# Graph attention over edges: four message columns on VectorE, none on ScalarE, and one signal for the messages

## The chip, the cores and the metric

The kernel runs on one core of a Trainium2 chip. The metric is the device time of one execution in microseconds. A core has TensorE (PE; its weight loads are shown as PEld), VectorE (DVE), ScalarE (ACT), GpSimd (POOL) and SyncE (SP), each with its own stream of instructions; they meet through semaphores. A name such as DVEq is an engine's sequencer, which runs register arithmetic, branches and semaphore steps.

## What is computed

The program runs four layers on 6250 nodes of 256 numbers: graph attention, a mixture of experts, a graph sum and a second mixture of experts. The change touches the first of them only. Cut to that:

```python
def _L0_gnn_ref(feat, src, dst, W, attn_src, attn_dst, pos_attn_src, pos_attn_dst):
    ft = (content @ W).reshape(N, H, D)              # H = 4 heads of D = 64
    ...
    e = (s_src + p_src)[src] + (s_dst + p_dst)[dst]
    e = jax.nn.leaky_relu(e, negative_slope=0.2)
    emax = jax.ops.segment_max(e, dst, num_segments=N)
    ex = jnp.exp(e - emax[dst])
    denom = jax.ops.segment_sum(ex, dst, num_segments=N)
    a = ex / denom[dst]
    msg = ft[src] * a[:, :, None]
    out = jax.ops.segment_sum(msg, dst, num_segments=N)
```

There are 200000 edges, sorted by destination.

## The kernel before

The edges are cut into 196 chunks of 1024: 128 partitions by 8 columns (K = 8), in two halves of four columns (HK = 4). The nodes are cut into 49 blocks of 128. Since the edges are sorted, a chunk meets one block of destinations, or two, or more; `load_span` (L542 to L546) reads the first and the last of them from a small table in memory, and every engine loops over the same pairs of chunk and block. The work of the stage is in `attend_bounded`, written as one stream per engine, whose order is the order of the code; nothing else schedules it.

**GpSimd**, `gather_rows` (L556 to L569): for each chunk eight indirect gathers, one for each column, bring the source rows (256 features and 4 scores) into `rows[u]`, one of four buffers (NR = 4). Before a chunk it waits for `idx_ready` (ScalarE has copied the indices) and `rows_free` (VectorE has finished with the buffer four chunks back).

**ScalarE** (L719 to L749): for each chunk it waits for the gathers, copies the indices of the chunk four ahead (L573) and computes exponentials of the scores into `ab` (L734, L735). For each pair it copies the transposed one-hot matrices (L741), and then, in each half, multiplies the last of the four columns (KV = 3) by its weights, head by head (L746), and signals `last_msg_ready`.

**TensorE** (L752 to L790): for each pair it transposes the eight one-hot matrices (L769), multiplies them with the block's factors (L775), and then adds the messages of all eight columns into `accp` with one matmul per column (L787). These eight matmuls appear as 16 records; the text calls them a burst. The first column of a half waits for `msg_ready`, the fourth for `last_msg_ready`.

**VectorE** (L793 to L860): for each pair it finds the local destination (L824), writes the two halves of the one-hot matrix (L829; there are two sets of these, taken in turn by chunk, so that two pairs of one chunk use the same set and wait for `main_done`), adds the burst of the pair before to the block's sum (L814), and then in each half sums the factors (L839), makes the pair of candidate weights (L842), takes their maximum into the message tile (L846) and into PSUM (L847), and multiplies three of the four columns of the gathered rows by them (L849). A message row holds four heads of 64 products and one weight, 65 words each. After the last pair of a chunk it waits for both message signals and frees the buffer:

```python
dve.wait_ge(msg_ready, after(dve.snap(r) * 2))
alone(c, dve)
dve.wait_ge(last_msg_ready, after(dve.snap(r) * 2))
dve.sem_inc(rows_free, 1)
```

`alone` (L143 to L146) is an increment of a semaphore that nobody waits for: it makes the wait ahead of it an instruction of its own. SyncE copies lists of edge units during the stage; its instructions are not changed.

Of the kernel before, what the change touches and what calls it, by code (L numbers as in the profile page):

```python
# [8 lines left out]
ALU = mybir.AluOpType  # L9
ACT = mybir.ActivationFunctionType  # L10
# [3 lines left out]
P = 128  # L14
# [47 lines left out]
def after(n):  # L62

    return n + 1
# [84 lines left out]
def spread(ap, shape):  # L149

    return ap.broadcast_to(shape)
# [382 lines left out]
def unless_wide(c, eng):  # L534
    return eng.If_eq(width(c, eng), 0)
# [122 lines left out]
def attend_bounded(c, tab, src_units, src_runs):  # L658
# [4 lines left out]
    nc, z = c.nc, c.z  # L663
    c.phase = "attend_bounded"
    T, K, HK, NR, H, HD, D, A = z.T, z.K, z.HK, z.NR, z.H, z.HD, z.D, z.A
    KV = HK - 1
    with ExitStack() as ctx:
        s = lambda n: c.sem(ctx, n)
        rows = [c.sb(ctx, f"rows{u}", [P, K, D + H]) for u in range(NR)]
# [6 lines left out]
        msg = [c.sb(ctx, f"msg{h}", [P, HK, H, A]) for h in range(2)]  # L676
# [5 lines left out]
        weight = c.ps(ctx, "weight", [P, 2, HK, H])  # L682
        gathered = [[g] for g in c.gathered]
        names = ("idx_ready", "rows_free", "ab_ready", "dve_step", "onehot_ready", "turned", "oht_ready", "fe_ready",
                 "w_ready", "msg_ready", "last_msg_ready", "main_done", "acc_added", "final_step", "nodes_ready")
        (idx_ready, rows_free, ab_ready, dve_step, onehot_ready, turned, oht_ready, fe_ready,
         w_ready, msg_ready, last_msg_ready, main_done, acc_added, final_step, nodes_ready) = (s(n) for n in names)
        run_st = s("run_st")
        block = c.block(ctx)

# [27 lines left out]
        @block.scalar  # L718
        def _(act):  # L719
            with unless_wide(c, act):  # L720
                for u in range(NR):
                    copy_indices(c, act, u, idx, u).then_inc(idx_ready, 1)
                r = act.alloc_register(f"{c.phase}_pairs")
                act.reg_mov(r, 0)
                with act.Fori(0, z.NB // NR) as i:
                    for u in range(NR):
                        sc = NR * i + u

                        act.wait_ge(gathered[u][0], (i + 1) * 16 * K)
                        alone(c, act)  # L730
                        copy_indices(c, act, sc + NR, idx, u).then_inc(idx_ready, 1)
                        lo, hi = load_span(act, c, sc)

                        act.activation(ab[u][:, :, 0, :], rows[u][:, :, D:], ACT.Exp, bias=c.less_top[:, 0:1])  # L734
                        act.activation(ab[u][:, :, 1, :], rows[u][:, :, D:], ACT.Exp, bias=c.less_top[:, 1:2],  # L735
                                       scale=NEG_SLOPE).then_inc(ab_ready, 1)
                        with act.Fori(lo, hi) as b:
                            t = act.snap(r)
                            for h in range(2):
                                act.wait_ge(turned, after(2 * t + h + 1))  # L740
                                act.activation(oht[h][:, :], tp[h][:, :], ACT.Copy).then_inc(oht_ready, 1)  # L741

                            for h in range(2):
                                act.wait_ge(w_ready, after(8 * t + 4 * h + 3))
                                for n in range(H):
                                    last = act.activation(msg[h][:, KV, n, 0:HD], rows[u][:, h * HK + KV, n * HD:(n + 1) * HD],  # L746
                                                          ACT.Copy, scale=msg[h][:, KV, n, HD:])
                                last.then_inc(last_msg_ready, 1)
                            act.reg_add(r, r, 1)  # L749

        @block.tensor
        def _(pe):  # L752
            with unless_wide(c, pe):

                pe.sem_inc(main_done, 2)
                r = pe.alloc_register(f"{c.phase}_pairs")
                pe.reg_mov(r, 0)
                with pe.Fori(0, z.NB // NR) as i:
                    for u in range(NR):
                        lo, hi = load_span(pe, c, NR * i + u)  # L760
                        with pe.Fori(lo, hi) as b:
                            t = pe.snap(r)


                            for h in range(2):
                                pe.wait_ge(onehot_ready, after(2 * t + h + 1))
                                for k in range(HK):
                                    bits = oh[u % 2][h][:, k, :].bitcast(BF16).rearrange("p (d w) -> p d w", w=2)[:, :, 1]
                                    last = pe.transpose(tp[h][:, k * P:(k + 1) * P], bits, c.ident_b[:, :])  # L769
                                last.then_inc(turned, 1)  # L770

                            for h in range(2):
                                pe.wait_ge(oht_ready, after(2 * t + h + 1))
                                for k in range(HK):
                                    last = pe.matmul(fe[h][:, k, :, :].rearrange("p n f -> p (n f)"), oht[h][:, k * P:(k + 1) * P],  # L775
                                                     c.factors[:, ds(b, 1), :, :].rearrange("p a n f -> p (a n f)"),
                                                     start=True, stop=True)
                                last.then_inc(fe_ready, 1)

                            pe.wait_ge(acc_added, after(t))  # L780
                            for h in range(2):
                                for k in range(HK):
                                    if k == 0:
                                        pe.wait_ge(msg_ready, after(2 * t + h + 1))
                                    if k == KV:
                                        pe.wait_ge(last_msg_ready, after(2 * t + h + 1))
                                    last = pe.matmul(accp[:, 0:H * A], oh[u % 2][h][:, k, :], msg[h][:, k, :, :].rearrange("p h a -> p (h a)"),  # L787
                                                     start=(h == 0 and k == 0), stop=(h == 1 and k == HK - 1))
                                last.then_inc(main_done, 1)
                            pe.reg_add(r, r, 1)  # L790

        @block.vector
        def _(dve):  # L793
            with unless_wide(c, dve):
# [8 lines left out]
                r = dve.alloc_register(f"{c.phase}_pairs")  # L803
# [12 lines left out]
                with dve.Fori(0, z.NB // NR) as i:  # L816
                    for u in range(NR):
                        sc = NR * i + u
                        lo, hi = load_span(dve, c, sc)
                        with dve.Fori(lo, hi) as b:  # L820
                            t = dve.snap(r)
# [15 lines left out]
                            for h in range(2):  # L837
                                dve.wait_ge(fe_ready, after(2 * t + h + 1))
                                dve.tensor_reduce(factor[h][:, :, :], fe[h][:, :, :, :].rearrange("p k n f -> p k f n"),  # L839
                                                  AX.X, ALU.add).then_inc(w_ready, 1)  # L840
                                dve.wait_ge(w_ready, after(8 * t + 4 * h + 1))
                                dve.tensor_tensor(pair[h][:, :, :, :].rearrange("p k n h -> p k (n h)"),  # L842
                                                  ab[u][:, h * HK:(h + 1) * HK, :, :].rearrange("p k n h -> p k (n h)"),
                                                  factor[h][:, :, :], ALU.mult).then_inc(w_ready, 1)
                                dve.wait_ge(w_ready, after(8 * t + 4 * h + 2))
                                dve.tensor_tensor(msg[h][:, :, :, HD], pair[h][:, :, 0, :], pair[h][:, :, 1, :], ALU.max).then_inc(w_ready, 1)  # L846
                                dve.tensor_tensor(weight[:, h, :, :], pair[h][:, :, 0, :], pair[h][:, :, 1, :], ALU.max).then_inc(w_ready, 1)  # L847
                                dve.wait_ge(w_ready, after(8 * t + 4 * h + 4))
                                dve.tensor_tensor(msg[h][:, 0:KV, :, 0:HD],  # L849
                                                  rows[u][:, h * HK:h * HK + KV, 0:D].rearrange("p k (h d) -> p k h d", h=H),  # L850
                                                  spread(weight[:, h, 0:KV, :].unsqueeze(3), [P, KV, H, HD]), ALU.mult).then_inc(msg_ready, 1)
                            dve.reg_add(r, r, 1)
                            dve.reg_mov(used[u % 2], r)
                            dve.reg_mov(last_b, b)

                        dve.wait_ge(msg_ready, after(dve.snap(r) * 2))
                        alone(c, dve)
                        dve.wait_ge(last_msg_ready, after(dve.snap(r) * 2))
                        dve.sem_inc(rows_free, 1)
                dve.wait_ge(main_done, after(dve.snap(r) * 2 + 2))  # L860
                fin = Chain(dve, final_step)
# [1477 lines left out]
```

## Time and profile before

| | |
|---|---|
| median of 3 runs | 5461.42 us (5456.31 to 5464.3) |
| profiled execution | 5458.94 us |
| its span | 5457.2 us |
| mean granted TensorE clock | 0.876 |
| busy: PE, DVE, ACT, POOL | 3932.0, 2287.5, 1628.3, 3434.5 us |

The span runs from the first to the last instruction. Busy times are over all stages. Windows and timelines count in microseconds from the start of the span. L12 is line 12 of the kernel. A granted clock of 1.00 is 2.4 GHz, 0.50 is 1.2 GHz. "issue" as a releaser means that the engine waited for nothing that the profile shows, so for its own sequencer or a register value.

### The profile page before, as it was taken

The page shows a single profiled execution, that of the slowest core. Times are in us where ns is not written, and L with a number is a line of the kernel's source. Part 1 is how long each engine was busy: PE and PEld are TensorE (multiplying, and loading weights), DVE is VectorE, ACT ScalarE, POOL GpSimd, SP SyncE. Part 2 cuts the span into 40 slices and gives each one's busy share as a digit, 9 for nine tenths or more (in the row PEclk, how much of TensorE's full clock was granted, in tenths as well). Part 3 has the DMA queues.
Part 4 walks back from the last instruction along what each step waited for, and adds up shares of the span by engine and source line. Part 5 has one row for each costly group of instructions (what it writes and reads, how often), then busy time and mean ns, then how long its engine had stood idle before and what let it go on. Part 6 is the DMA issues. An engine that isn't in the chain of part 4 may idle for free. (4 is left out here: it accounts for less than half of the span.)

```text
span 5457.2 us, 86592 instructions
## 1 busy us (share of the span) xinstructions
PE 3932.0 (72%) x17861; PEld 2626.5 (48%) x17951; DVE 2287.5 (42%) x5853; ACT 1628.3 (30%) x4163; POOL 3434.5 (63%) x3577
## 2 busy tenths in 40 slices
PE   3466667667666666743899537999898987886867
PEld 2354555555555555532566414555555544453434
DVE  3455555666666666665222512333232322222211
ACT  1133444444444444443232501222121211120112
POOL 0277777777666666616222167777777777777774
PEclk8678888898988889865999778999999998897978
DMA  2244443333333333313322665555555555555553
GB/s 81 66 109 108 108 108 106 106 106 106 96 94 93 93 89 90 87 25 112 102 91 85 208 205 158 161 161 160 161 157 160 160 161 161 155 162 158 159 159 107
DMA packets 372892, 678.44 MB, mean 124 GB/s; under 512 B 157982, under 2 KB 225677, under 8 KB 372711
## 3 DMA queue, kind: packets, MB, share of 16 engines
q0 software_dynamic: 201152, 594.94, 39.0%
q1 hardware_dynamic: 136046, 50.25, 3.7%
q10 hardware_dynamic: 35641, 32.63, 1.9%
q8 instruction: 23, 0.38, 0.0%
q14 instruction: 30, 0.25, 0.0%
HBM read 616.23 MB, written 62.24 MB: 124 GB/s over the span
## 5 line engine op out<-in xcount | busy, mean ns | idle before, releaser
L1832 POOL DMA_INDIRECT sums_and_experts_rows<-rows_sums,sums_and_experts_idx x1760 | 1719.4, 977 | 590.1 <-issue 562.3
L567 POOL DMA_INDIRECT attend_bounded_rows<-rows_attention,attend_bounded_idx x1568 | 1483.7, 946 | 836.2 <-issue 608.6
L787 PE MATMUL attend_bounded_accp<-attend_bounded_msg,attend_bounded_oh 128*128 128x260 f32 x3904 | 1152.9, 460 | 346.5 <-DVE attend_bounded_msg L849 346.5
L787 PEld LDWEIGHTS attend_bounded_accp<-attend_bounded_msg,attend_bounded_oh 128*128 128x128 f32 x3904 | 887.8, 233 | 536.0 <-issue 363.4
L1881 PE MATMUL sums_and_experts_accp<-sums_and_experts_rows,sums_and_experts_oh 128*128 x1709 | 658.1, 423 | 341.3 <-SPq L1848 280.3
L2020 ACT ACTIVATE sums_and_experts_hid<-sums_and_experts_up,all_aff 128x512 f32<-128x512 f32 (+1 forms) x416 | 311.3, 752 | 1058.3 <-PE sums_and_experts_up L1922 563.3
L746 ACT ACTIVATE attend_bounded_msg<-attend_bounded_rows,attend_bounded_msg 128x64 f32<-128x64 f32 x1952 | 519.2, 337 | 287.6 <-DVE attend_bounded_msg L846 282.6
L1882 PE MATMUL sums_and_experts_accp<-sums_and_experts_rows,sums_and_experts_oh 128*128 x1752 | 525.3, 300 | 75.0 <-SPq L1848 72.9
L1881 PEld LDWEIGHTS sums_and_experts_accp<-sums_and_experts_rows,sums_and_experts_oh 128*128 x1752 | 183.6, 105 | 704.1 <-issue 572.5
L849 DVE TENSOR_TENSOR attend_bounded_msg<-attend_bounded_rows,attend_bounded_weight 128x768 f32<-128x768 f32 x488 | 465.4, 954 | 16.9
L741 ACT ACTIVATE attend_bounded_oht<-attend_bounded_tp 128x512 bf16<-128x512 bf16 x488 | 280.7, 594 | 613.6 <-PE attend_bounded_tp L769 608.1
L2119 DVE TENSOR_TENSOR sums_and_experts_oh<-sums_and_experts_nodes,all_dst_all 128x512 f32 x438 | 303.4, 693 | 223.2 <-PE sums_and_experts_accp L1882 154.1
L2130 DVE COPY sums_and_experts_both<-sums_and_experts_accp 128x256 f32<-128x256 f32 x49 | 20.8, 424 | 885.7 <-PE sums_and_experts_accp L1889 885.7
L829 DVE TENSOR_TENSOR attend_bounded_oh<-attend_bounded_nodes,attend_bounded_dl 128x512 f32<-128x512 f32 x488 | 318.8, 687 | 144.4 <-PE attend_bounded_accp L787 116.2
L1950 PE MATMUL sums_and_experts_yp<-sums_and_experts_wos,sums_and_experts_hid 128*128 128x256 f32 x1568 | 363.2, 385 | 15.9 <-ACT sums_and_experts_hid L2020 11.7
L1922 PE MATMUL sums_and_experts_up<-sums_and_experts_xt,sums_and_experts_w1s 128*128 128x512 f32 (+1 forms) x832 | 362.7, 579 | 11.1 <-ACT sums_and_experts_xt L2029 11.1
L1933 PE MATMUL sums_and_experts_up<-sums_and_experts_hid,sums_and_experts_w2s 128*128 128x512 f32 (+1 forms) x832 | 354.8, 569 | 0.2 <-ACT sums_and_experts_hid L2020 0.2
L1950 PEld LDWEIGHTS sums_and_experts_yp<-sums_and_experts_wos,sums_and_experts_hid 128*128 128x128 f32 x1568 | 297.9, 192 | 96.8 <-issue 47.7
L769 PE MATMUL attend_bounded_tp<-all_ident_b,attend_bounded_oh 128*128 128x128 bf16 x1952 | 187.9, 222 | 191.8 <-DVE attend_bounded_oh L829 189.7
L1440 POOL DMA_INDIRECT results<-experts_gelu_y,experts_gelu_to x108 | 104.4, 966 | 323.4 <-DVE experts_gelu_y L1562 323.4
L2193 DVE SCALAR_TENSOR_TENSOR all_res<-sums_and_experts_yp,sums_and_experts_gates,all_res 128x256 f32 (+1 forms) x392 | 170.1, 479 | 310.0 <-PE sums_and_experts_yp L1950 308.6
L769 PEld LDWEIGHTS attend_bounded_tp<-all_ident_b,attend_bounded_oh 128*128 128x128 bf16 x1952 | 121.0, 98 | 292.2 <-DVE attend_bounded_oh L829 271.6
(261 smaller groups left out, 3890.8 us busy)
## 6 DMA issues: line engine op xcount, KB each, us to landing
sums_and_experts_rows<-rows_sums,sums_and_experts_idx POOLq DMA_INDIRECT x1760, 3.1
attend_bounded_rows<-rows_attention,attend_bounded_idx POOLq DMA_INDIRECT x1568
experts_gelu_rows<-slot_rows SPq DMA_DIRECT2D x28, 516.0 KB, 3.8
collect_y<-results POOLq DMA_DIRECT2D x14, 896.0 KB, 7.3
rows_sums<-collect_thirds SPq DMA_DIRECT2D x7, 1344.0 KB, 5.2
src_runs<-src_units SPq DMA_DIRECT2D x438, 2.0 KB
sums_and_experts_own<-turned_rows ACTq DMA_DIRECT2D x53, 128.0 KB, 2.9
rows_attention<-project_rows SPq DMA_DIRECT2D x7, 910.0 KB, 4.2
```

What stands on the lines that cost most here:

```text
L567: pool.indirect_dma_start(rows[u][:, k, :], None, tab, bass.IndirectOffsetOnAxis(ap=idx[u][:, k:k + 1], axis=0)).then_inc(gathered[u][k * ...
L746: last = act.activation(msg[h][:, KV, n, 0:HD], rows[u][:, h * HK + KV, n * HD:(n + 1) * HD], ACT.Copy, scale=msg[h][:, KV, n, HD:])
L787: last = pe.matmul(accp[:, 0:H * A], oh[u % 2][h][:, k, :], msg[h][:, k, :, :].rearrange("p h a -> p (h a)"), start=(h == 0 and k == 0), s ...
L829: dve.tensor_tensor(oh[u % 2][h][:, :, :], spread(nodes[:, :].unsqueeze(1), [P, HK, P]), spread(dl[u % 2][:, h * HK:(h + 1) * HK].unsqueez ...
L849: dve.tensor_tensor(msg[h][:, 0:KV, :, 0:HD], rows[u][:, h * HK:h * HK + KV, 0:D].rearrange("p k (h d) -> p k h d", h=H), spread(weight[:, ...
L1832: pool.indirect_dma_start(rows[k][:, u, :], None, tab, bass.IndirectOffsetOnAxis(ap=idx[:, u, k:k + 1], axis=0)).then_inc(gathered[u], 16)
L1881: pe.matmul(acc[:, :], mine, rows[k][:, ds(slot, 1), 0:2 * D].rearrange("p a d -> p (a d)"), start=False, stop=False)
L1882: last = pe.matmul(acc[:, 0:D], mine, rows[k][:, ds(slot, 1), 2 * D:].rearrange("p a d -> p (a d)"), start=False, stop=False)
L1922: last = pe.matmul(up[hc][:, 0:n], w1s[:, e, k, hc * P:(hc + 1) * P], xt[:, k, 0:n], start=(k == 0), stop=(k == KC - 1))
L1933: last = pe.matmul(up[2 + hc][:, 0:n], w2s[:, e, k, hc * P:(hc + 1) * P], hid[0][:, k, 0:n], start=(k == 0), stop=(k == KC - 1))
L1950: last = pe.matmul(yp[j // 2][:, (j % 2) * D:(j % 2 + 1) * D], hid[1][:, hc, j * P:(j + 1) * P], wos[:, e, hc, :], start=(hc == 0), stop=( ...
L2020: act.activation(hid[layer][:, hc, 0:n], up[2 * layer + hc][:, 0:n], ACT.Relu, scale=c.aff[:, layer, 0, e * HC + hc:e * HC + hc + 1], bias ...
```

## The change

In each half VectorE multiplies all four columns (HK in place of KV); ScalarE's four activations are gone, and so is the signal `last_msg_ready` with its three waits, one on TensorE, one on VectorE, and ScalarE's wait for the weights.

```diff
-    KV = HK - 1
...
@@ scalar
-                            for h in range(2):
-                                act.wait_ge(w_ready, after(8 * t + 4 * h + 3))
-                                for n in range(H):
-                                    last = act.activation(msg[h][:, KV, n, 0:HD], rows[u][:, h * HK + KV, n * HD:(n + 1) * HD],
-                                                          ACT.Copy, scale=msg[h][:, KV, n, HD:])
-                                last.then_inc(last_msg_ready, 1)
...
@@ tensor
                                     if k == 0:
                                         pe.wait_ge(msg_ready, after(2 * t + h + 1))
-                                    if k == KV:
-                                        pe.wait_ge(last_msg_ready, after(2 * t + h + 1))
...
@@ vector
-                                dve.tensor_tensor(msg[h][:, 0:KV, :, 0:HD],
-                                                  rows[u][:, h * HK:h * HK + KV, 0:D].rearrange("p k (h d) -> p k h d", h=H),
-                                                  spread(weight[:, h, 0:KV, :].unsqueeze(3), [P, KV, H, HD]), ALU.mult).then_inc(msg_ready, 1)
+                                dve.tensor_tensor(msg[h][:, :, :, 0:HD],
+                                                  rows[u][:, h * HK:(h + 1) * HK, 0:D].rearrange("p k (h d) -> p k h d", h=H),
+                                                  spread(weight[:, h, :, :].unsqueeze(3), [P, HK, H, HD]), ALU.mult).then_inc(msg_ready, 1)
...
                         dve.wait_ge(msg_ready, after(dve.snap(r) * 2))
                         alone(c, dve)
-                        dve.wait_ge(last_msg_ready, after(dve.snap(r) * 2))
                         dve.sem_inc(rows_free, 1)
```

On VectorE, from the second half's multiplication to the fetch of the next chunk's first bound, the built program holds these rows before (ISA and register rows are the sequencer's; the number is the line):

```order
L849 TENSOR_TENSOR attend_bounded_msg<-attend_bounded_rows,attend_bounded_weight 128x12x64 [waits attend_bounded_w_ready]
L852 ISA
L820 COMPARE_AND_BRANCH
L856 ISA
L858 ISA [waits attend_bounded_msg_ready]
L544 ISA [waits attend_bounded_last_msg_ready]
L544 TENSOR_LOAD all_spans
```

and in the same place of the changed kernel, whose lines from here on are lower by 10:

```order
L839 TENSOR_TENSOR attend_bounded_msg<-attend_bounded_rows,attend_bounded_weight 128x16x64 [waits attend_bounded_w_ready]
L842 ISA
L810 COMPARE_AND_BRANCH
L846 ISA
L544 ISA [waits attend_bounded_msg_ready]
L544 TENSOR_LOAD all_spans
```

The multiplication has 16 rows of 64 in place of 12, and the step at L858, which computes what the second wait compares with, is gone. The other instructions of VectorE keep their order.

## Rows read from the trace of the kernel before

**Rows 1.** the page's groups; after the bars: busy us, mean ns, idle before

```profile
L787 PE MATMUL attend_bounded_accp<-attend_bounded_msg,attend_bounded_oh 128*128 128x260 f32 x3904 | 1152.9, 460 | 346.5 <-DVE attend_bounded_msg L849 346.5
...
L746 ACT ACTIVATE attend_bounded_msg<-attend_bounded_rows,attend_bounded_msg 128x64 f32<-128x64 f32 x1952 | 519.2, 337 | 287.6 <-DVE attend_bounded_msg L846 282.6
...
L849 DVE TENSOR_TENSOR attend_bounded_msg<-attend_bounded_rows,attend_bounded_weight 128x768 f32<-128x768 f32 x488 | 465.4, 954 | 16.9
...
L829 DVE TENSOR_TENSOR attend_bounded_oh<-attend_bounded_nodes,attend_bounded_dl 128x512 f32<-128x512 f32 x488 | 318.8, 687 | 144.4 <-PE attend_bounded_accp L787 116.2
```

**Rows 2.** one line's view, L787: min/median/max ns, first and last start

```profile
L787 PE MATMUL attend_bounded_accp<-attend_bounded_msg,attend_bounded_oh x3904: 382/383/774, 254.0 to 2360.9; 128*128 128x260 f32 x196
```

**Rows 3.** windows of L567, then of L849: busy us (count), PEclk, DMA share

```profile
300.00:800.00 500.00, 378.14 (x401) 0.85 0.41 108
800.00:1300.00 500.00, 378.38 (x400) 0.88 0.40 107
...
1800.00:2300.00 500.00, 319.23 (x339) 0.90 0.33 90
...
800.00:1300.00 500.00, 112.54 (x118) 0.88 0.40 107
```

**Rows 4.** timeline of ScalarE: start us, length us, instruction, [idle before it, releaser]

```profile
796.54 0.21 ACT L573 ACTIVATE attend_bounded_idx<-all_src_all 128x8 int32 x1 [3.70 <-DMA attend_bounded_rows<-rows_attention,attend_bounded_idx]
...
976.70 0.21 ACT L573 ACTIVATE attend_bounded_idx<-all_src_all 128x8 int32 x1 [0.87 <-DMA attend_bounded_rows<-rows_attention,attend_bounded_idx]
```

**Rows 5.** timeline of VectorE, two chunks from 1204.5 us

```profile
1204.51 0.95 DVE L849 TENSOR_TENSOR attend_bounded_msg<-attend_bounded_rows,attend_bounded_weight 128x768 f32<-128x768 f32 x1
...
1207.74 0.23 DVE L824 TENSOR_SCALAR attend_bounded_dl<-all_dst_all,all_base 128x8 f32 x1 [2.27 <-issue]
...
1216.43 0.23 DVE L824 TENSOR_SCALAR attend_bounded_dl<-all_dst_all,all_base 128x8 f32 x1 [2.65 <-issue]
...
1219.84 0.95 DVE L849 TENSOR_TENSOR attend_bounded_msg<-attend_bounded_rows,attend_bounded_weight 128x768 f32<-128x768 f32 x1
...
1221.52 0.95 DVE L849 TENSOR_TENSOR attend_bounded_msg<-attend_bounded_rows,attend_bounded_weight 128x768 f32<-128x768 f32 x1
...
1222.97 0.69 DVE L829 TENSOR_TENSOR attend_bounded_oh<-attend_bounded_nodes,attend_bounded_dl 128x512 f32<-128x512 f32 x1 [0.35 <-PE attend_bounded_accp L787]
1224.72 0.69 DVE L829 TENSOR_TENSOR attend_bounded_oh<-attend_bounded_nodes,attend_bounded_dl 128x512 f32<-128x512 f32 x1 [1.06 <-PE attend_bounded_accp L787]
...
1231.87 0.23 DVE L824 TENSOR_SCALAR attend_bounded_dl<-all_dst_all,all_base 128x8 f32 x1 [2.42 <-issue]
```

**Rows 6.** timeline of TensorE over the same chunks

```profile
1203.93 3.75 PE L787 MATMUL attend_bounded_accp<-attend_bounded_msg,attend_bounded_oh 128*128 128x260 f32 x16 [1.55 <-DVE attend_bounded_msg L849]
...
1212.25 5.43 PE L787 MATMUL attend_bounded_accp<-attend_bounded_msg,attend_bounded_oh 128*128 128x260 f32 x16 [1.44 <-DVE attend_bounded_msg L849]
1217.55 0.40 PE L769 MATMUL attend_bounded_tp<-all_ident_b,attend_bounded_oh 128*128 128x128 bf16 x4
...
1220.94 3.75 PE L787 MATMUL attend_bounded_accp<-attend_bounded_msg,attend_bounded_oh 128*128 128x260 f32 x16 [1.44 <-DVE attend_bounded_msg L849]
```

**Rows 7.** window in the slow burst: us, PE, PEld busy, PEclk, DMA share

```profile
1212.30:1215.60 3.30, 3.30 (x8) 2.62 (x9) 0.50 0.36 95
```

**Rows 8.** one line's view, L1278, the wide addition of another stage

```profile
L1278 DVE TENSOR_TENSOR all_res<-all_res,ombine_attention_slotted x7: 2024/2024/2026, 2394.2 to 2523.4; 128x1792 f32<-128x1792 f32 x7
```

**Rows 9.** timeline of ScalarE beside VectorE's multiplication at 1221.52

```profile
1221.44 1.06 ACT L746 ACTIVATE attend_bounded_msg<-attend_bounded_rows,attend_bounded_msg 128x64 f32<-128x64 f32 x4 [0.62 <-DVE attend_bounded_msg L846]
```

**Rows 10.** VectorE's sequencer between 1205.5 and 1206, lines L858 and L544

```profile
L858 DVEq FUSED_REGOPS  x1: 63/63/63, 1205.6 to 1205.6; - x1
...
L544 DVEq FUSED_REGOPS  x1: 89/89/89, 1205.8 to 1205.8; - x1
```

**Rows 11.** starts of pairs (L824) and of chunks (L573) from 800 us

```profile
L824 DVE TENSOR_SCALAR attend_bounded_dl<-all_dst_all,all_base x185: 222/231/471, 802.7 to 2352.7; 128x8 f32 x185
...
L573 ACT ACTIVATE attend_bounded_idx<-all_src_all x140: 191/193/208, 812.1 to 2350.4; 128x8 int32 x140
```

More of the change, by code:

```diff
@@ L684, in attend_bounded @@
         names = ("idx_ready", "rows_free", "ab_ready", "dve_step", "onehot_ready", "turned", "oht_ready", "fe_ready",
-                 "w_ready", "msg_ready", "last_msg_ready", "main_done", "acc_added", "final_step", "nodes_ready")
+                 "w_ready", "msg_ready", "main_done", "acc_added", "final_step", "nodes_ready")
         (idx_ready, rows_free, ab_ready, dve_step, onehot_ready, turned, oht_ready, fe_ready,
-         w_ready, msg_ready, last_msg_ready, main_done, acc_added, final_step, nodes_ready) = (s(n) for n in names)
+         w_ready, msg_ready, main_done, acc_added, final_step, nodes_ready) = (s(n) for n in names)
         run_st = s("run_st")
```

## The prediction

> **What bounds the kernel now.** I first looked for the stretch in which the changed lines run. The page puts L787, L746 and L849, the lines of the edge stage, at 1152.9, 519.2 and 465.4 us of busy time [rows 1], and the matmuls of L787 run from 254 to 2361 us [rows 2]; the time after that belongs to other stages, which the change leaves alone. The page's chain of waits stays inside the last stage, so here the windows, the timeline and the waits have to say what sets the end.
>
> The windows show two regimes [rows 3]. GpSimd gathers eight times per chunk. It issues 401 gathers in the 500 us from 300, one every 1.25 us, so a chunk every 10.0 us, which is as fast as it ever goes; the same rate holds from 800. From 1800 it issues only 339, a chunk every 11.8 us: it now waits for rows to come free. A chunk whose edges span two node blocks costs two pairs of chunk and block, each with two multiplications on VectorE: the 118 from 800 are 59 pairs for 50 chunks, and later there are more pairs for fewer chunks. So the gathers set the pace early, the compute loop late. Where it changes over: ScalarE still waits 3.70 us for a gather at 796.54, and its last wait for one is 0.87 us at 976.70 [rows 4].
>
> The loop itself is in the timeline of VectorE [rows 5]. A chunk with one pair takes from 1207.74 to 1216.43, 8.69 us; the chunk with two from 1216.43 to 1231.87, 15.44 us. In the first case VectorE has no wait of note except the fetch of the next chunk's bounds, 2.65 us of "issue" after the second multiplication: one serial chain, compare, weights, multiply, multiply, next chunk. In the second case the second pair needs the same one-hot buffers, and both compares wait for TensorE (0.35 and 1.06 us): the end of the first pair's burst of 16 matmul records is on the path. A burst takes 3.75 us at the full granted clock of 2.4 GHz or 5.43 us where part of it ran at 1.2 GHz (granted 0.50 in that stretch) [rows 6, 7].
>
> **The four columns on VectorE.** The multiplication grows from 768 to 1024 elements per partition. It takes 954 ns at 768; the compare of 512 elements takes 687 ns and an addition of 1792 elements 2024 ns [rows 1, 8]. The slopes are (954-687)/256 = 1.04 and (2024-954)/1024 = 1.04 ns per element, so 256 more cost 0.27 us. The lower bound is nothing, should the width be hidden (rival 4), the upper one the mean cost of an element now, 954/768 = 1.24 ns, or 0.32 us. Vector Engine (DVE) Microarchitecture Reference in the Trainium skill, under "Measured stream behaviour on trn2", has a rule against this estimate: a port keeps its full rate only for runs that start on an even word, and pairs on odd words cost 1.30 ns per column. Every second head of a message tile starts on an odd word, as a head is 65 words wide, and by that rule the growth would be 0.33 us, and the sum some 0.06 x 2 x 140 = 17 us higher. The row disagrees: at that price 768 elements alone would be 1.00 us, and they take 0.954.
>
> **ScalarE's part.** Four activations per half, 1.06 us together (1221.44 to 1222.50), end 0.03 us after VectorE's own multiplication, 1221.52 to 1222.47 [rows 5, 9]. They run beside it, so removing 519 us of ScalarE work gives nothing back by itself. What did hide there was a quarter of the messages, and that cover is gone. TensorE asks for the fourth column only after three columns' matmuls, long after both writers have finished, so its removed wait is also worth nothing.
>
> **One signal.** After the last pair of a chunk VectorE ran a step of register arithmetic at L858, 63 ns, then signalled and began the fetch at 1205.8 [rows 10]. The order shows that step gone. I take 0.11 us per chunk for the step with its gap. The bounds are zero and the whole 0.34 us from the end of the multiplication (1204.51 + 0.95 = 1205.46 [rows 5]) to the fetch, since nothing can start before the messages exist.
>
> **Per chunk.** One pair: two multiplications add 0.53, less 0.11, so +0.42 us. After a slow burst TensorE is the late one: the next transposes at 1217.55 show no wait for VectorE, and the burst ended at 1217.68 [rows 6]. It shifts only by the first multiplication, +0.27. The mean burst is 1152.9/244 = 4.72 us, so (4.72-3.75)/(5.43-3.75) = 58% of all bursts are slow. Second pairs are nearly always fast, which leaves about two thirds for the others: on average +0.32 us. Two pairs: +0.27 until the burst starts; +0.08 within it at full clock, since the second half's messages now come 1.68+0.27 = 1.95 us after the first's and half a burst is 1.87 us; +0.53 for the second pair; -0.11. That is +0.77, or +0.69 with a slow burst: +0.72.
>
> **How many count.** Until 800 the kernel always gets back to the gathers' pace: 1.3 us spare per single chunk (10.0-8.7) still leave 0.9 after the change. From 800 to 1300 it no longer does: 50 chunks with 59 pairs make 41 x 9.0 + 9 x 16.2 = 515 us against 500. From 800 to the end there are 185 pairs in 140 chunks [rows 11], hence 45 double and 95 single chunks: 95 x 0.32 + 45 x 0.72 = 30.4 + 32.4 = 63 us.
>
> **The clock.** A slow burst follows a long stretch without one: from 1207.68 to 1212.25, 4.57 us, and the burst is slow; from 1217.68 to 1220.94, 3.26 us, and it is fast [rows 6]. The change lengthens those stretches by 0.27 to 0.42 us. TensorE: Matmul & The Clock Gate in the Trainium skill ("What's actually happening") says that the throttled state is the default and activity lifts it; by that rule, the trace agrees, more bursts fall slow. VectorE waited 116.2 us for L787, at about 48 second pairs, so 2.4 us each, between 1.41 (the 0.35 and 1.06 above, first burst fast) and 3.09 (first burst slow, 1.68 more) [rows 1]: about 60% of first bursts, 27 of 45, are slow. My estimate is six more, 10 us, and 2 us from singles that become bound by TensorE: +12. The bounds are none, and all 18 more with most singles bound as well, about +45.
>
> Sum: 63 + 12 = 75 us. The profiled execution took 5458.94 us (span 5457.2), 2.5 us below the median of the runs, so 5534 against it and **5536** for a median.
>
> **Rivals.**
> 1. The clock does not move: 63 us, 5524. For: the lengthening is small. Against: the slow and fast bursts alternate closely with the quiet before them.
> 2. Nearly all bursts fall slow: 63+45, 5569. Against: a quiet of 3.26+0.3 us is still far from 4.57.
> 3. The turnaround gives up all of its 0.34 us: 0.23 x 140 = 32 us less, 5504. Against: the multiplication's own signal must still arrive.
> 4. Faster: ScalarE's reads and writes of the same tiles slow VectorE now, and without them 1024 elements take the 0.95 us of today. Then only the step is saved, 0.11 x 140 = 15 us, so 5446. It decides when the multiplication grows by less than 0.055 us. Against: the 1792-element row, from another stage with no such activations beside it, lies on the same line as 768.
> 5. No change: the gathers bound the kernel to the end, 5461. For: GpSimd is the busiest engine of the early windows. Against: 339 gathers from 1800 where it could issue 400, and no wait for one after 976.70.
>
> **Chances.** Forecast 0.56; rival 1 0.18; rival 2 0.09; rival 3 0.13; rival 4 0.02; rival 5 0.02. The range 5503 to 5564 takes in rivals 1 and 3, the growth at 0.32 us (+14, 5550) and half of the way to rival 2; it leaves out most of 2, and 4 and 5. A measurement of this kernel can tell about 0.2%, 11 us, from no change; only rivals 4 and 5 lie near or below that: faster 0.02, same 0.02, slower 0.96.
>
> **What would show it.** L746 is gone; the multiplication reads 1024 elements at 1.22 us. Single chunks take 9.0 to 9.1 us, double ones 16.2. In the 500 us from 300 there are still 400 gathers; from 800 about 390, from 1300 about 340. The stage ends some 75 us later and everything after it keeps its length. The idle time before L824 shrinks by about 0.1 us per chunk. The forecast is wrong in its first term if the multiplication is not near 1.22 us, in its count if GpSimd still gathers without a pause after 1350, and in its clock term if VectorE's wait for L787 at second pairs stays at 2.4 us.

## The result

The changed kernel takes 5840.75 us (median of 4 runs, 5837.81 to 5843.69) against 5462.73 us for the kernel before (median of 4, one run more than above): the ratio is 1.0698, with a 95% interval of 1.0685 to 1.0711. It is slower by 378 us. The prediction was 75 us slower, 5536 us with a range of 5503 to 5564; the sign was right and the size was off by a factor of five.

The page of the changed kernel, in its first and second parts (busy time of each engine; granted clock of TensorE in 40 slices, in tenths):

```profile
span 5841.9 us, 83955 instructions
...
PE 4383.6 (75%) x17861; PEld 2987.4 (51%) x17951; DVE 2428.6 (42%) x5853; ACT 1098.9 (19%) x2211; POOL 3432.2 (59%) x3577
...
PEclk8666666666666666666579987899999999988988
```

ScalarE is busy for 529 us less, most of it the 519 us of L746 [rows 1], and VectorE for 141 us more. But TensorE, with 17861 instructions in both traces, is busy for 4383.6 us instead of 3932.0: it runs slower. In the slices of the edge stage the granted clock stands at 6 tenths; in the later slices it is as high as before. The groups of the stage in the page (busy us, mean ns | idle before, releaser) answer to [rows 1]:

```profile
L777 PE MATMUL attend_bounded_accp<-attend_bounded_msg,attend_bounded_oh 128*128 128x260 f32 x3904 | 1647.6, 611 | 422.2 <-DVE attend_bounded_msg L839 422.2
...
L839 DVE TENSOR_TENSOR attend_bounded_msg<-attend_bounded_rows,attend_bounded_weight 128x1024 f32<-128x1024 f32 x488 | 595.8, 1221 | 16.8
...
L819 DVE TENSOR_TENSOR attend_bounded_oh<-attend_bounded_nodes,attend_bounded_dl 128x512 f32<-128x512 f32 x488 | 319.0, 687 | 226.9 <-PE attend_bounded_accp L777 198.8
```

The multiplication takes 1221 ns, as estimated. The message matmuls take 1647.6 us for 244 bursts, 6.75 us each, where they took 4.72. The timeline of TensorE shows that they are all alike (start, length, in brackets the wait before):

```profile
1207.11 6.75 PE L777 MATMUL attend_bounded_accp<-attend_bounded_msg,attend_bounded_oh 128*128 128x260 f32 x16 [1.82 <-DVE attend_bounded_msg L839]
1213.70 0.61 PE L761 MATMUL attend_bounded_tp<-all_ident_b,attend_bounded_oh 128*128 128x128 bf16 x8
...
1217.35 6.75 PE L777 MATMUL attend_bounded_accp<-attend_bounded_msg,attend_bounded_oh 128*128 128x260 f32 x16 [1.82 <-DVE attend_bounded_msg L839]
```

In the kernel before, bursts of 3.75 us stood between bursts of 5.43 us [rows 6]. Windows over TensorE in the same stretch (length, busy, granted clock, DMA share, GB/s) show where each burst lies:

```profile
1207.20:1213.10 5.90, 5.90 (x14) 0.50 0.39 101
1213.30:1216.50 3.20, 1.54 (x19) 1.00 0.32 87
1216.70:1223.40 6.70, 6.05 (x14) 0.50 0.39 104
```

Fourteen of the burst's 16 records lie in the window at 0.50, that is at 1.2 GHz. The clock rises when the burst is nearly over, stays at 2.4 GHz through the quiet that follows (the time from the end of one burst to the start of the next, in which TensorE has little to do), and falls again before the next burst. This repeats from chunk to chunk. The windows of the gathers, L567, answer to [rows 3]; the clock, the number after the count, is the same in all of them:

```profile
300.00:800.00 500.00, 359.50 (x381) 0.67 0.39 103
800.00:1300.00 500.00, 316.40 (x335) 0.67 0.33 89
...
1800.00:2300.00 500.00, 267.35 (x283) 0.67 0.28 76
```

GpSimd gathers 381 times where it gathered 401 times: the loop is now slower than the gathers from the start. ScalarE still waits for a gather at first, but a little less in each chunk, and for the last time at 437 us; in the kernel before the last such wait was at 977 us [rows 4]. From the starts of L814 and L573, which answer to [rows 11]:

```profile
L814 DVE TENSOR_SCALAR attend_bounded_dl<-all_dst_all,all_base x185: 223/231/353, 850.4 to 2736.8; 128x8 f32 x185
...
L573 ACT ACTIVATE attend_bounded_idx<-all_src_all x140: 200/210/213, 857.4 to 2730.6; 128x8 int32 x140
```

The same 185 pairs begin at 850.4 instead of 802.7, so 48 us are lost before them. From there to the start of the last pair it takes 1886.4 us instead of 1550.0, which is 336 us more. Together that is 384 us, of 385 by which the span grew: all of the loss is in this stage. Timed from start to start, a chunk with one pair (95 of them) takes 10.22 us on average instead of 8.54, one with two pairs (44) takes 20.51 instead of 16.51.

### The profile page after: what moved, and what is told of

Read it like the earlier page. It is cut to its first block and busy times, and to the rows that moved or that the text cites. A ratio compares the mean times of both kernels' runs of the same rounds, so it can differ in the third digit from the quotient of the medians.

```text
span 5841.9 us, 83955 instructions
## 1 busy us (share of the span) xinstructions
PE 4383.6 (75%) x17861; PEld 2987.4 (51%) x17951; DVE 2428.6 (42%) x5853; ACT 1098.9 (19%) x2211; POOL 3432.2 (59%) x3577
## 5 line engine op out<-in xcount | busy, mean ns | idle before, releaser
L567 POOL DMA_INDIRECT attend_bounded_rows<-rows_attention,attend_bounded_idx x1568 | 1482.5, 945 | 1213.3 <-issue 986.0
L777 PE MATMUL attend_bounded_accp<-attend_bounded_msg,attend_bounded_oh 128*128 128x260 f32 x3904 | 1647.6, 611 | 422.2 <-DVE attend_bounded_msg L839 422.2
L777 PEld LDWEIGHTS attend_bounded_accp<-attend_bounded_msg,attend_bounded_oh 128*128 128x128 f32 x3904 | 1236.6, 324 | 758.0 <-issue 439.3
L839 DVE TENSOR_TENSOR attend_bounded_msg<-attend_bounded_rows,attend_bounded_weight 128x1024 f32<-128x1024 f32 x488 | 595.8, 1221 | 16.8
L819 DVE TENSOR_TENSOR attend_bounded_oh<-attend_bounded_nodes,attend_bounded_dl 128x512 f32<-128x512 f32 x488 | 319.0, 687 | 226.9 <-PE attend_bounded_accp L777 198.8
L767 PE MATMUL attend_bounded_fe<-layer_factors,attend_bounded_oht 128*128 x1952 | 126.8, 176 | 164.7 <-ACT attend_bounded_oht L740 133.7
L1911 PEld LDWEIGHTS sums_and_experts_up<-sums_and_experts_xt,sums_and_experts_w1s 128*128 128x128 f32 x832 | 156.2, 195 | 181.3 <-issue 164.4
L814 DVE TENSOR_SCALAR attend_bounded_dl<-all_dst_all,all_base 128x8 f32 x244 | 58.1, 238 | 447.1 <-issue 447.1
```

The source lines that it names most:

```text
L567: pool.indirect_dma_start(rows[u][:, k, :], None, tab, bass.IndirectOffsetOnAxis(ap=idx[u][:, k:k + 1], axis=0)).then_inc(gathered[u][k * ...
L819: dve.tensor_tensor(oh[u % 2][h][:, :, :], spread(nodes[:, :].unsqueeze(1), [P, HK, P]), spread(dl[u % 2][:, h * HK:(h + 1) * HK].unsqueez ...
L839: dve.tensor_tensor(msg[h][:, :, :, 0:HD], rows[u][:, h * HK:(h + 1) * HK, 0:D].rearrange("p k (h d) -> p k h d", h=H), spread(weight[:, h ...
L1911: last = pe.matmul(up[hc][:, 0:n], w1s[:, e, k, hc * P:(hc + 1) * P], xt[:, k, 0:n], start=(k == 0), stop=(k == KC - 1))
```

## The experiments

Times are medians. Ratios are to the kernel before, measured on the same chip, with their 95% intervals. The mean burst is the busy time of the message matmuls over 244.

| run | time, us | ratio | mean burst, us |
|---|---|---|---|
| the change | 5840.75 | 1.0698 (1.0685 to 1.0711) | 6.75 |
| width768 | 5479.44 | 1.0036 (1.0023 to 1.0049) | 4.90 |
| width896 | 5549.24 | 1.0167 (1.0150 to 1.0184) | 5.23 |
| width960 | 5618.48 | 1.0286 (1.0266 to 1.0306) | 5.49 |
| scalar_spare | 5837.91 | 1.0696 (1.0678 to 1.0714) | 6.67 |
| before_delay288 | 5840.79 | 1.0702 (1.0685 to 1.0720) | 6.76 |
| after_delay192 | 5845.19 | 1.0708 (1.0691 to 1.0726) | 6.62 |
| after_tiny6 | 5848.15 | 1.0714 (1.0696 to 1.0732) | 6.67 |
| after_fill4 | 5510.61 | 1.0095 (1.0078 to 1.0112) | 4.42 |
| after_fill6 | 5496.44 | 1.0062 (1.0045 to 1.0079) | 4.03 |
| before_fill2 | 5453.24 | 0.9987 (0.9977 to 0.9996) | 4.56 |
| before_fill4 | 5424.70 | 0.9935 (0.9918 to 0.9952) | 4.24 |
| before_fill6 | 5431.69 | 0.9942 (0.9926 to 0.9959) | 4.00 |

### Which part of the change does it

The first question was whether the loss comes from VectorE's longer multiplication or from the absence of ScalarE's work and of the second signal. **width768** is the changed kernel with a shorter multiplication. It leaves out the last 16 of the 64 features of every head, which are zeroed once at the start, so its output is not the right one:

```diff
-dve.tensor_tensor(msg[h][:, :, :, 0:HD], ... [P, HK, H, HD]), ALU.mult)
+dve.tensor_tensor(msg[h][:, :, :, 0:48], ... [P, HK, H, 48]), ALU.mult)
```

> Leaves out the last quarter (16 of 64 features) of every head's messages, which stay zero, so VectorE multiplies 768 elements as before, with ScalarE's activations and the second signal gone as in the change. Theory L (length: the 0.27 us more in each VectorE multiplication moves the bursts against TensorE's clock): bursts are a mix of 3.75 and 5.43 us again, clock near 0.87, time 5440 to 5465. Theory S (the absence of ScalarE's activations or of the second signal is what lowers the clock): bursts of 6.75 us, clock near 0.785, time near 5840.

The bursts are mixed again and nearly all of the loss is gone, as theory L says. The upper end of its range was missed by 14 us. The turnaround between chunks did get shorter, as the idle time before L816 shows in that line's view, first the kernel before (its L824), then width768:

```profile
  issue: 472.4, 196
```

```profile
  issue: 447.3, 196
```

That is 0.13 us per chunk. The kernel is still slower than before by 0.36%. The mean burst rose from 4.72 to 4.90 us, so I read this as a shorter loop that meets the clock less well; it was not tried apart.

**scalar_spare** takes the other part. It is the changed kernel with ScalarE's work kept:

```diff
+for h in range(2):
+    act.wait_ge(w_ready, after(8 * t + 4 * h + 3))
+    for n in range(H):
+        act.activation(spare[h][:, n, :], rows[u][:, h * HK + HK - 1, n * HD:(n + 1) * HD],
+                       ACT.Copy, scale=msg[h][:, HK - 1, n, HD:]).then_inc(spare_ready, 1)
```

VectorE waits for `spare_ready` before it frees the rows, so the second wait of the turnaround is back as well; TensorE's second wait is not.

> The changed kernel, in which ScalarE keeps its eight activations per pair but writes them to a tile that nobody reads. Theory L: nothing comes back, bursts stay at 6.75 us and the time within 1% of 5840. Theory S: the clock returns to about 0.87 and the time to about 5530.

Nothing comes back. The absence of ScalarE's activations and of VectorE's second wait is not what lowers the clock.

### Is it the granted clock

**after_fill4** and **after_fill6** add TensorE work to the changed kernel in the quiet between the factor matmuls and the messages:

```diff
 last.then_inc(fe_ready, 1)
+for n in range(4):        # 6 in after_fill6
+    pe.matmul(junk[:, 0:512], c.ident_b[:, :], oht[1][:, 0:512], start=True, stop=True)
 pe.wait_ge(acc_added, after(t))
```

> The changed kernel plus four matmuls of 512 columns per pair between the factor matmuls and the messages, into a spare bank that nobody reads. If the granted clock is the cause, more TensorE work in the quiet stretch keeps it up: bursts near 3.75 us, clock over 0.95, VectorE no longer waits long at second pairs, time 5460 to 5530. If the time comes from anything else, the added work costs time: 5840 or more.

> The changed kernel with six added matmuls. The messages come 0.27 us later than before, so six fit more easily than in before_fill6. If the clock is kept up: bursts 3.75 to 3.9 us almost throughout and 5470 to 5500, which is below after_fill4's 5511; if the matmuls themselves get in the way, above it.

Both give back nearly all of the 378 us: 330 and 344 us, for work that computes nothing. Neither holds the clock throughout. With four the granted clock is 0.88 to 0.92 in the windows of the stage, not over 0.95 as expected, and 17 of the 244 bursts still exceed 6.2 us; with six none does, and the mean burst is 4.03 us. In the timeline of TensorE of after_fill6:

```profile
1209.66 1.46 PE L774 MATMUL attend_bounded_junk<-attend_bounded_oht,all_ident_b 128*128 128x512 bf16 x6
1211.52 3.88 PE L780 MATMUL attend_bounded_accp<-attend_bounded_msg,attend_bounded_oh 128*128 128x260 f32 x16 [0.41 <-DVE attend_bounded_msg L842]
...
1218.41 2.72 PE L774 MATMUL attend_bounded_junk<-attend_bounded_oht,all_ident_b 128*128 128x512 bf16 x6
1220.93 4.04 PE L780 MATMUL attend_bounded_accp<-attend_bounded_msg,attend_bounded_oh 128*128 128x260 f32 x16
```

The first six end 0.41 us before the messages come, and the burst takes 3.88 us. The second six meet a low clock and take 2.72 us, but then the burst itself finds the clock at 2.4 GHz: 4.04 us. The windows of its L780 (length, PE busy, PEld busy, clock, DMA share, GB/s):

```profile
800.00:1300.00 500.00, 229.94 (x922) 178.61 (x923) 0.93 0.39 105
1300.00:1800.00 500.00, 232.15 (x929) 181.22 (x927) 0.92 0.35 94
```

**after_tiny6** is the control: the same six instructions in the same place, with `0:8` in place of `0:512`.

> The changed kernel with the six added matmuls of after_fill6 cut from 512 to 8 columns each: the same instructions, almost no work. If it is the amount of TensorE work in the quiet stretch that holds the clock: as the changed kernel, bursts of 6.75 us and 5830 to 5860. If instructions alone or the changed order of TensorE's queue does it: near 5500.

It runs as the changed kernel does. So it is the amount of TensorE work, not the instructions or the order in TensorE's queue, that holds the clock.

### Is the delay alone enough

**before_delay288** changes nothing that the change changes. ScalarE's column and both signals are there; VectorE has one operation more ahead of each multiplication:

```diff
 dve.tensor_tensor(weight[:, h, :, :], pair[h][:, :, 0, :], pair[h][:, :, 1, :], ALU.max).then_inc(w_ready, 1)
+dve.tensor_tensor(slack[:, 0, 0:288], slack[:, 1, 0:288], spread(nodes[:, 0:1], [P, 288]), ALU.mult)
 dve.wait_ge(w_ready, after(8 * t + 4 * h + 4))
```

> The kernel before, ScalarE's column and both signals kept, with one VectorE multiplication of 288 elements into a spare tile ahead of each message multiplication, which shifts the messages by about as much as the change does (0.25 to 0.3 us each). If the delay of the messages alone does it: bursts at 6.75 us, clock near 0.79, time 5800 to 5860, though nothing of the change is in it. If the change's other parts are needed: 5530 to 5560.

The time is 5840.79 us, the changed kernel's to 0.1 us. The timelines of its VectorE and TensorE:

```profile
1211.82 0.95 DVE L852 TENSOR_TENSOR attend_bounded_msg<-attend_bounded_rows,attend_bounded_weight 128x768 f32<-128x768 f32 x1
...
1213.74 0.94 DVE L852 TENSOR_TENSOR attend_bounded_msg<-attend_bounded_rows,attend_bounded_weight 128x768 f32<-128x768 f32 x1
```

```profile
1202.67 6.79 PE L788 MATMUL attend_bounded_accp<-attend_bounded_msg,attend_bounded_oh 128*128 128x260 f32 x16 [1.78 <-DVE attend_bounded_msg L852]
1212.91 6.79 PE L788 MATMUL attend_bounded_accp<-attend_bounded_msg,attend_bounded_oh 128*128 128x260 f32 x16 [1.79 <-DVE attend_bounded_msg L852]
1223.15 6.79 PE L788 MATMUL attend_bounded_accp<-attend_bounded_msg,attend_bounded_oh 128*128 128x260 f32 x16 [1.79 <-DVE attend_bounded_msg L852]
```

The two multiplications of a pair start 1.92 us apart, which is 0.24 more than the 1.68 of the kernel before [rows 5]; in the changed kernel it is 1.95. A delay of a quarter of a microsecond in each half is enough to bring about the whole loss, with ScalarE's work, all signals and complete messages in place. That the two times agree to 0.1 us says less: the run after_delay192 below shows that the time hardly depends on the delay there.

### How the loss grows with the delay

**width896** and **width960** are as width768, with 56 and 60 features.

> Leaves out the last eighth of every head's messages: 896 elements, so half of the added length, about 1.09 us for a multiplication. Theory L with a gradual effect (each 0.01 us costs its share): near 5650. Theory L with a capture (a pattern of the clock in which the loop is caught from some length on): either near 5490 with mixed bursts or near 5840 with 6.75 us bursts, nothing between. Theory S: near 5840.

> 960 of 1024 elements in each multiplication, the last 4 features of every head left out (zero). Theory G (gradual: each further 0.067 us costs about what the step from 768 to 896 did, 35 us per 64 elements): near 5585. Theory K (capture: from some length on the loop settles into the repeating pattern of one part of the clock at 2.4 and two at 1.2 GHz, with all bursts at 6.75 us, as in runs of a few bursts at 896): the share of 6.75 us bursts is far above that of 896, time between 5700 and 5830.

In the expectations capture means that the loop settles into a repeating pattern with the clock, in which every burst is long, as in the changed kernel. Neither theory was quite right. At 896 the time lies between the two values that capture allowed, and at 960 above the straight line and below the captured kernel. From 768 to 896 elements 64 more cost 35 us, the next 64 cost 69, the last 64 cost 222. The granted clock of the page, in the order 896, 960:

```profile
PEclk8678888887787889875799867999999998897988
```

```profile
PEclk8687788787877787875699877999999999987978
```

The timeline of TensorE at 960 shows that slow bursts are still followed by a fast one:

```profile
1206.79 5.12 PE L777 MATMUL attend_bounded_accp<-attend_bounded_msg,attend_bounded_oh 128*128 128x260 f32 x16 [1.76 <-DVE attend_bounded_msg L841]
1215.34 5.43 PE L777 MATMUL attend_bounded_accp<-attend_bounded_msg,attend_bounded_oh 128*128 128x260 f32 x16 [1.30 <-DVE attend_bounded_msg L841]
1224.19 3.82 PE L777 MATMUL attend_bounded_accp<-attend_bounded_msg,attend_bounded_oh 128*128 128x260 f32 x16 [1.75 <-DVE attend_bounded_msg L841]
```

About a third of all bursts there exceed 6.2 us, a fifth at 896 and all at 1024. So the share of the longest bursts grows first. At 0.20 us more per multiplication (1154 ns at 960) the loop still gets free again and again; at 0.24 us (before_delay288) and 0.27 us (the change) it is caught for good. These three are not quite one series, since before_delay288 keeps the longer turnaround between chunks.

**after_delay192** goes the other way, further: `slack` with 192 elements in the changed kernel.

> The changed kernel with a further VectorE multiplication of 192 elements ahead of each message multiplication, 0.15 to 0.2 us more for each. If in the repeating pattern TensorE's slow bursts bound the loop and VectorE has time to spare: little or nothing more, 5840 to 5870, and the interval between chunks stays at about 10.2 us. If VectorE's chain bounds it: 0.3 to 0.4 us per pair, 5900 to 5930. If the longer loop leaves the pattern: bursts mixed again and the time below 5800.

It costs next to nothing, 4 us. The multiplications start 2.08 us apart instead of 1.95, yet a single chunk takes as long as in the changed kernel:

```profile
1211.99 0.23 DVE L816 TENSOR_SCALAR attend_bounded_dl<-all_dst_all,all_base 128x8 f32 x1 [2.28 <-issue]
...
1222.10 0.25 DVE L816 TENSOR_SCALAR attend_bounded_dl<-all_dst_all,all_base 128x8 f32 x1 [2.15 <-issue]
```

The message comes later, so more of the burst falls into the time at full clock, 6.62 us in place of 6.75, and this repays the delay. In all four captured kernels (the change, scalar_spare, before_delay288, after_delay192) and in after_tiny6 a single chunk takes 10.22 or 10.23 us on average and a double one 20.50 or 20.51. In that state neither a little more work on VectorE nor the gathers set the time.

### The kernel before with the clock held

**before_fill2**, **before_fill4** and **before_fill6** put the added matmuls into the kernel before.

> The kernel before with two added matmuls of 512 columns. If the gain grows with the work added until the clock is held: between 5425 (four) and 5460 (none), near 5440. If two are already enough, they delay least and it is the fastest, 5405 to 5420.

> The kernel before plus four matmuls of 512 columns per pair in TensorE's quiet stretch. If slow bursts cost the kernel before at its two-block chunks (27 of 45 at 1.68 us, and singles bound by TensorE), the clock rises over 0.92 in the stage and the time falls to 5410 to 5440. If the added matmuls delay the messages (they end after the messages are there), it is 5460 to 5490.

> As before_fill4 with six. At 2.4 GHz six take some 1.3 us of the 1.45 us that TensorE waits for messages, so nothing is delayed and the clock stays up more surely: 5405 to 5430. At 1.2 GHz they take 2.6 us and delay the burst by over 1 us; if that is frequent, 5460 or more.

All are faster than before, and four gave the lowest median of this study, 0.65% less (0.48 to 0.82%). Two are too few to hold the clock: their gain is 0.1%, 8 us, below the expected one. With four, VectorE's waits are:

```profile
DVE attend_bounded_oh L832 <- PE attend_bounded_accp L790: 84.4, 93, 2.0
```

The wait at second pairs fell from 116.2 us [rows 1] to 84.4, and the granted clock from 800 us on is 0.91 to 0.93, about the 0.92 that was expected. With six the mean burst is shorter still, 4.00 us, but TensorE now waits for messages for only 3.7 us in all, against 81.6 with four, so the added matmuls themselves have begun to hold up the messages. The time is 7 us more, just above the range expected, and the intervals of the two overlap.

## Why the prediction missed

**The VectorE term held, the step at the turnaround too.** The multiplication was to take 1.22 us and takes 1.221. The dearer price that the prediction set aside stands in Vector Engine (DVE) Microarchitecture Reference in the Trainium skill, under "Measured stream behaviour on trn2", for pairs that start on an odd word in both sources, whereas here it is the written tile whose heads start so. At that price 1024 elements would take 1.33 us, as an estimate; the run shows 1.221. The turnaround gave 0.13 us per chunk where I took 0.11. With the clock nearly held in both, before_fill6 against after_fill6, single chunks go from 8.48 to 8.88 us, +0.40 where +0.42 was computed for a fast burst, and double ones from 16.02 to 16.69, +0.67 where it was +0.77. The kernels differ by 5496.4-5431.7 = 65 us where the sum said 63. Part of that closeness is luck: the 63 is a mean over fast and slow bursts, and for fast bursts alone the same working gives 95 x 0.42 + 45 x 0.77 = 75 us. The pair with four added matmuls differs by 86 us, with 17 bursts above 6.2 us left in the changed one against 3.

**The clock term failed.** It was +12 us and is about 300: of the 378 us, 65 to 86 are the difference that stays when matmuls are added to both kernels, which leaves 292 to 313. Two steps are wrong in it, and a third falls with it.

First, its unit. I took 5.43 us [rows 6] for a slow burst, from the one that I showed, and let the upper bound be all bursts slow at that length. But that is a burst of which only a part ran at 1.2 GHz. In the changed kernel nearly the whole burst does, and it takes 6.75 us. So even rival 2, the one with the right mechanism, ended at 5569. The kernel before already had seven bursts above 6.2 us in the part of the stage before 800 us, such as this one:

```profile
281.23 6.72 PE L787 MATMUL attend_bounded_accp<-attend_bounded_msg,attend_bounded_oh 128*128 128x260 f32 x16 [1.55 <-DVE attend_bounded_msg L849]
```

Second, its argument against rival 2, that a quiet of 3.26 + 0.3 us "is still far from 4.57". That was read from two bursts, and other bursts of the same trace speak against it:

```profile
1294.64 5.21 PE L787 MATMUL attend_bounded_accp<-attend_bounded_msg,attend_bounded_oh 128*128 128x260 f32 x16 [1.55 <-DVE attend_bounded_msg L849]
...
1303.33 5.43 PE L787 MATMUL attend_bounded_accp<-attend_bounded_msg,attend_bounded_oh 128*128 128x260 f32 x16 [1.45 <-DVE attend_bounded_msg L849]
```

The quiet between these two is 3.48 us, and the second is slow. Over the whole stage of the kernel before, all 106 bursts after a quiet of 4 us or more are slow, but so are 25 of the 126 after 3.2 to 3.4 us and 7 of the 8 after 3.4 to 3.6 us, which is where 0.3 us more would move most of them. Nor does the length of the quiet decide alone: 3 bursts after 3.6 to 4.0 us are fast. In the changed kernel the quiet is 1213.86 to 1217.35, 3.49 us, shorter than the 4.57 which came before a slow burst, and the clock falls every time. What changed is where the burst lies against the clock's rise and fall: it ends soon after the rise, so that the time at 2.4 GHz is spent mostly on the quiet. And what the prediction treated as a chance for each burst is, as I read these timelines, a loop that feeds back: a slow burst delays the next chunk by as much as it takes to be slow again. TensorE: Matmul & The Clock Gate in the Trainium skill says under "HAM oscillation — how this bites in real kernels" that a loop with a pause in each round can start every round throttled; the runs agree, as a repeating clock of 0.67 on average in every window. The prediction had drawn on the Trainium skill there for the direction only.

Third, its count put the stage before 800 us at nothing, since the kernel "always gets back to the gathers' pace". In the captured state it does not: 48 us are lost there. With the clock nearly held it does, as the first full chunk after 800 us begins at 814.7 us in after_fill6 and at 814.8 in the kernel before. (A trifle beside it: the 185 pairs are 96 single and 44 double chunks and the second pair of one begun earlier, not 95 and 45.)

The chances were too sure of a size for the same reason. Its sign that the clock term was wrong came out too, in another way than it was put: VectorE's wait for the message matmuls at second pairs did not stay at 116.2 us but rose to 198.8.

**What is open.** That the captured state holds against a shift of VectorE by another 0.13 us is shown, and that it is left when TensorE has more work in the quiet. Why it catches between 0.20 and 0.24 us of delay is argued from the timelines and not tried apart; nor was the loop started in another state to see whether a kernel near that edge has two lasting speeds.

## What to carry to other kernels

Where TensorE works in bursts with a pause in each round, read the granted clock together with the length of each burst before pricing a change on another engine: a delay of a quarter of a microsecond here cost 0.40 us per single chunk by its own weight and another 1.28 us through the clock. Price the clock with a burst that runs wholly at 1.2 GHz, and count with a jump instead of a share. Look at all bursts of a trace, not at two, before saying that a pause is too short to matter. And try a few matmuls that compute nothing in the pause: four took 0.65% off the kernel before, six 344 us off the changed one.

## What the runs showed of the hardware

The loop and the clock fell into step: five kernels with different work on VectorE, ScalarE and TensorE all took 10.22 or 10.23 us for a single chunk and twice that, to 0.1 us, for a double one, with a mean granted clock of 0.67 in the windows of the stage (0.69 in the first window of two of them). I had not expected that a longer operation could be free there (0.13 us more per multiplication, 4 us in all, within the spread of the runs). Nor had I expected that the same instructions could keep TensorE busy for 11% longer over the whole program (4383.6 against 3932.0 us).
